# Input split moved into the square-root chain, GpSimd order, late norm statistics, wider dummy products and a new load order in a conditioned transformer block

### What is the reference?

```python
ada = (silu(cond_BD) @ Wada.T + bada).reshape(Bs, 1, 6, Cx)
gamma1, gamma2, scale1, scale2, shift1, shift2 = [ada[:, :, i, :] for i in range(6)]

def attn(xin):                      # H = 16 heads, D = 16
    qkv = (xin @ Wqkv.T + concat([q_bias, 0, v_bias])).reshape(Bs, Lx, 3, H, D)
    q, k, v = ...                   # by head
    sm = exp(minimum(scale_mul_log, log(100.0)))
    qn = q / maximum(norm(q, axis=-1), 1e-12) * sm
    kn = k / maximum(norm(k, axis=-1), 1e-12)
    p = softmax(einsum('bhqd,bhkd->bhqk', qn, kn) + attn_bias)
    return einsum('bhqk,bhkd->bhqd', p, v) ... @ Wproj.T + bproj

x = x + attn(_ln(x) * (scale1 + 1.0) + shift1) * gamma1
h = gelu_tanh((_ln(x) * (scale2 + 1.0) + shift2) @ Wfc1.T + bfc1)     # 1024 hidden
x = x + (h @ Wfc2.T + bfc2) * gamma2
```

### What does the change do?

The split of the modulated input (`split_xm`) moves from behind the query normalisation into the square-root chain (`between`), beside `o_low`. GpSimd waits for the normalised queries before it normalises the next input, and adds the value bias after it. The second norm's statistics move to rounds 4 to 7, with one square root for pairs 2 to 5 after round 7. Statistics of inputs 4 to 7 (`stats_x(2)`), the normalisation and transposition of pair 2 and its modulation move ahead of round 0. The two weights of the multilayer stage are split with semaphores of their own: the first beside rounds 1 to 4 (its remainder a round later), the second in rounds 5, 6 and 7. VectorE's rounds are written out instead of looped. The dummies become 10 and 11 products of 512 columns instead of 18 and 20 of 128. Half of the first modulation weights moves to the other load queue, and the third part of x is loaded earlier.

```diff
--- before.py
+++ after.py
@@ -22,7 +22,7 @@
 W_PARTS = 4
-WARM = (18, 20)
+WARM = (10, 11)
 W_PART = HID * KT // W_PARTS
@@ -232,16 +232,17 @@
             load_x(0)
+            sp.dma_start(wada[:, :, 3 * C:4 * C], wada_in[:, :, 3 * C:4 * C]).then_inc(l_ada, 16)
             sp.dma_start(wq_raw[:, :, 0:2 * C], wqkv_in[:, :, 0:2 * C]).then_inc(l_qk, 16)
...
             sp.dma_start(wq_raw[:, :, 2 * C:], wqkv_in[:, :, 2 * C:]).then_inc(l_v, 16)
+            load_x(2)
+            sp.dma_start(wada[:, :, 4 * C:], wada_in[:, :, 4 * C:]).then_inc(l_ada2, 16)
             sp.dma_start(row[:, 0:ROW_QB], rows[0:ROW_QB].partition_broadcast(P)).then_inc(l_row, 16)
-            sp.dma_start(wada[:, :, 4 * C:], wada_in[:, :, 4 * C:]).then_inc(l_ada2, 16)
             sp.dma_start(wada[:, :, 0:2 * C], wada_in[:, :, 0:2 * C]).then_inc(l_gada, 16)
             sp.dma_start(bada_row[:, :], bada_rows.partition_broadcast(B)).then_inc(l_bada, 16)
-            load_x(2)
             sp.dma_start(wp_raw[:, :, :], wprojT.rearrange("(k p) n -> p k n", p=P)).then_inc(l_proj, 16)
@@ -273,7 +274,7 @@
             act.dma_start(col[:, :], cols).then_inc(l_col, 16)
-            act.dma_start(wada[:, :, 2 * C:4 * C], wada_in[:, :, 2 * C:4 * C]).then_inc(l_ada, 16)
+            act.dma_start(wada[:, :, 2 * C:3 * C], wada_in[:, :, 2 * C:3 * C]).then_inc(l_ada, 16)
             act.dma_start(cst[:, :], consts).then_inc(l_cst, 16)
@@ -343,13 +344,11 @@
-            def part_high(at):
-
-                act.wait_ge(l_fc1, 16)
-                act.wait_ge(l_fc2, 16)
-                part = bass.ds(at.times(W_PART, -W_PART), W_PART)
-                for raw, hi, lo in w_split:
-                    nc.scalar.activation(hi[:, part], raw[:, part], ACT.Copy).then_inc(w_hi_part.sem, 1)
+            def part_high(w, part, done):
+
+                raw, hi, lo = w_split[w]
+                part = bass.ds(part, W_PART)
+                nc.scalar.activation(hi[:, part], raw[:, part], ACT.Copy).then_inc(done, 1)
@@ -365,16 +364,16 @@
                 exps(at, 1, 1, general)
+                if split:
+                    part_high(0, at.times(W_PART, -W_PART), w1_hi_part)
                 if stage < 3:
...
                         qk_high(after, b)
-                if stage == 0:
-                    modulate(at.ahead(2), 0, t_done, xm_ready)
+                if stage < 2:
+                    squares(at.ahead(2), 0)
                 if stage == 3:
...
                 o_high(at, 0)
-                if stage < 2:
-                    squares(at.ahead(2), 0)
                 if stage < 1.5:
@@ -383,8 +382,9 @@
                     gelus(zero(), (1, 2))
-                if split:
-                    part_high(at)
+                if 1 < stage < 3:
+                    for part in ((0, 1) if stage == 1.5 else (2, 3)):
+                        part_high(1, part * W_PART, w2_hi_part)
                 values_out(at, 1)
@@ -430,6 +432,7 @@
                 squares(zero(1), 1)
+                modulate(zero(2), 0, t_done, xm_ready)
                 act.wait_ge(s_mod2, 1)
@@ -496,25 +499,35 @@
+            def part_low(w, part, done):
+
+                raw, hi, lo = w_split[w]
+                part = bass.ds(part, W_PART)
+                sub(lo[:, part], raw[:, part], hi[:, part]).then_inc(done, 1)
+
             def body(at, general, stage):
...
                     v_pad(at, 1)
+                if 0.5 < stage < 2:
+                    pool.wait_ge(w1_hi_part, at.times(1, -1))
+                    part_low(0, at.times(W_PART, -2 * W_PART), w1_lo_part)
                 if general:
...
                 if stage < 3:
-                    v_pad(at.ahead(1), 0)
+                    qkn_ready.wait(pool, at.ahead(1))
                 if stage < 1:
...
                     normalise(at.ahead(3))
+                if stage < 3:
+                    v_pad(at.ahead(1), 0)
                 if stage > 0:
                     residual(at.ahead(-1), 0, y_ready, g_ready, x1_ready)
-                if 0 < stage < 1.5:
-                    part = bass.ds(at.times(W_PART, -W_PART), W_PART)
-                    for n, (raw, hi, lo) in enumerate(w_split):
-                        w_hi_part.wait(pool, at, n - 1)
-                        sub(lo[:, part], raw[:, part], hi[:, part]).then_inc(w_lo_part.sem, 1)
+                if stage >= 2:
+                    for part in ((0, 1) if stage == 2 else (2, 3)):
+                        pool.wait_ge(w2_hi_part, part + 1)
+                        part_low(1, part * W_PART, w2_lo_part)
@@ -559,6 +572,7 @@
             def phases(general):
+                qkn_ready.wait(pool, zero())
                 for b in range(2):
@@ -740,48 +744,52 @@
-            def body(at, stage):
-
-                after, before = at.ahead(1), at.ahead(-1)
-                if stage < 3:
+            def body(n, look):
+
+                at, after, before = zero(n), zero(n + 1), zero(n - 1)
+                if n < NPAIR - 1:
                     link(norm_sums(after, 1))
-                if 1 <= stage < 3:
-                    x1_ready.wait(dve, at.ahead(-2))
-                    link(stats(at.ahead(-2), 1))
-                if stage > 0:
+                if look:
+                    x1_ready.wait(dve, zero(look[0]))
+                    link(stats(zero(look[0]), 1))
+                if n > 0:
                     divide(before, 1)
-                if stage < 3:
-                    factors = {0: (0, 4, 8), 0.5: (0, 8, B), 1.5: (1, 0, 8), 2: (1, 8, 10)}.get(stage)
-                    norms(None, factors, s_rstd1 if stage < 1 else None, (lambda: o_low(before, 1)) if stage > 0 else None)
+
+                def between():
+
+                    if n > 0:
+                        o_low(before, 1)
+                    if n < NPAIR - 1:
+                        v_done.wait(dve, after)
+                    if n < NPAIR - 2:
+                        split_xm(zero(n + 2), xm_ready, xm_hi_ready, xm_lo_ready)
+                    elif n == NPAIR - 2:
+                        split_xm(zero(), m_xm, m_hi, m_lo)
+
+                if n < NPAIR - 1:
+                    factors = {1: (0, 8, B), NPAIR - 3: (1, 0, 4)}.get(n)
+                    norms(None, factors, s_rstd1 if n == 1 else None, between)
                     for b in range(2):
...
                 else:
-                    o_low(before, 1)
-                if stage == 0:
-                    t_done.wait(dve, zero(1))
-                    normalise(zero(2), 0, xhat_ready)
+                    between()
+                if n == 0:
                     stats_x(3)
-                if stage < 2:
-                    if stage > 0:
-                        v_done.wait(dve, after)
-                    split_xm(at.ahead(2), xm_ready, xm_hi_ready, xm_lo_ready)
-                elif stage == 2:
-                    v_done.wait(dve, after)
-                    split_xm(zero(), m_xm, m_hi, m_lo)
-                if stage > 0:
+                if n > 0:
                     proj_out(before)
                 divide(at, 0)
-                if stage == 1.5:
-                    normalise2(zero())
-                elif stage == 2:
-                    normalise2(zero(1))
-                if stage < 3:
+                if n in (NPAIR - 3, NPAIR - 2):
+                    normalise2(zero(n - NPAIR + 3))
+                if n < NPAIR - 1:
                     qk_low(after, 0)
                 o_low(at, 0)
-                if stage < 3:
+                if n < NPAIR - 1:
                     qk_low(after, 1)
-                if stage < 2:
-                    norm_sums(at.ahead(2), 0)
+                if n < NPAIR - 2:
+                    norm_sums(zero(n + 2), 0)
+                for other in look[1:]:
+                    x1_ready.wait(dve, zero(other))
+                    link(stats(zero(other), 1))
@@ -823,7 +831,9 @@
             stats_x(1)
-            link(rstds(0, 2, 4))
+            stats_x(2)
+            link(rstds(0, 2, 8))
+            dve.sem_inc(s_rstd1, 1)
             t_done.wait(dve, zero())
@@ -833,6 +843,8 @@
             split_xm(zero(1), xm_ready, xm_hi_ready, xm_lo_ready)
+            t_done.wait(dve, zero(1))
+            normalise(zero(2), 0, xhat_ready)
             modulation(1, s_ada2, s_mod2)
@@ -840,15 +852,16 @@
             norm_sums(zero(1), 0)
-            stats_x(2)
-
-            body(zero(), 0)
+
+            body(0, ())
             stats_x(4)
-            body(zero(1), 0.5)
-            looped(lambda at: body(at, 1), 3, NPAIR - 3)
-            body(zero(NPAIR - 3), 1.5)
-            body(zero(NPAIR - 2), 2)
-            body(zero(NPAIR - 1), 3)
+            for n in range(1, NPAIR - 4):
+                body(n, ())
+            body(NPAIR - 4, (0,))
+            body(NPAIR - 3, (1,))
+            body(NPAIR - 2, (2, 3))
+            body(NPAIR - 1, (4, 5))
+            link(rstds(1, 4, 12))
@@ -906,10 +919,10 @@
             mlp(zero(), True, True)
-            late_stats(NPAIR - 3, NPAIR - 2)
```

(28 more changed lines are left out.)

### What does the profiler show before the change?

One profiled execution on the slowest core, in us unless ns is written; L12 is line 12 of the kernel. 1 busy time (PEld: TensorE's weight loads), 2 busy tenths in 40 slices (PEclk: granted clock), 3 DMA queues, 4 the chain that ended last, 5 costly groups with the idle time before them and its releaser, 6 DMA issues.

```text
span 251.0 us, 6240 instructions
## 1 busy us (share of the span) xinstructions
PE 220.9 (88%) x2268; PEld 201.2 (80%) x2268; DVE 190.3 (76%) x506; ACT 135.5 (54%) x311; POOL 99.5 (40%) x93
## 2 busy tenths in 40 slices
PE   6999955988879888797898767999999999999993
PEld 6887744877667676677778656999999999999993
DVE  5667997879998898998999625559865669955475
ACT  2414675476887768877787567362424344343400
POOL 3222213017545475454413330084353718081653
PEclk9999997799999999999999999999999999999999
DMA  6998072000000000006200000000101010101102
GB/s 230 317 353 303 7 256 83 0 3 1 0 0 0 0 0 3 0 0 245 94 0 3 3 1 3 0 3 1 42 0 42 0 42 0 42 0 44 42 3 86
DMA packets 8805, 14.12 MB, mean 56 GB/s; under 512 B 672, under 2 KB 6720, under 8 KB 8656
## 3 DMA queue, kind: packets, MB, share of 16 engines
q1 hardware_dynamic: 8224, 13.25, 15.3%
q10 hardware_dynamic: 560, 0.62, 0.8%
HBM read 11.73 MB, written 2.13 MB: 55 GB/s over the span
## 4 chain that ended last, share of the span: by engine, by line
PE 61%; DVE 22%; ACT 6%; issue 6%; DMA 2%; ACTq 1%; DVEq 0%
PE bank L948 45%; PE bank L1010 4%; PE bank L981 2%; PE bank L1018 2%; DVE n L688 2%; ACT xm L286 2%; DMA wada<-in_wadaT 2%; PE bank L1116 2%; PE bank L938 2%; DVE xhat L668 2%; ACT sq L292 1%; PE bank L995 1%; PE bank L1110 1%; DVE stat L640 1%; DVE o L727 1%
## 5 line engine op out<-in xcount | busy, mean ns | idle before, releaser
L342 ACT ACTIVATE prob<-bank,col 128x256 f32<-128x256 f32 x64 | 26.7, 472 | 45.2 <-PE bank L948 45.1
L450 POOL TENSOR_TENSOR hid_lo<-prob,hid_hi 128x512 fp32r<-128x512 f32 x16 | 20.9, 1320 | 51.9 <-DVE hid_hi L860 51.9
L948 PE MATMUL bank<-xm_hi,w_hi 128*128 128x256 f32 x128 | 36.6, 286 | 1.2 <-ACT wada L318 1.2
L948 PE MATMUL bank<-w_hi,hid_hi 128*128 128x256 f32 x128 | 36.2, 283 | 0.0
L948 PE MATMUL bank<-xm_hi,w_lo 128*128 128x256 f32 x128 | 36.1, 282 | 0.0
L948 PE MATMUL bank<-xm_lo,w_hi 128*128 128x256 f32 x128 | 36.0, 282 | 0.0
L948 PE MATMUL bank<-w_hi,hid_lo 128*128 128x256 f32 x128 | 35.8, 279 | 0.0
L948 PE MATMUL bank<-w_lo,hid_hi 128*128 128x256 f32 x128 | 35.8, 279 | 0.0
L468 POOL TENSOR_TENSOR vm<-vst,row 128x256 f32<-128x256 f32 x16 | 11.8, 740 | 49.8 <-PE bank L1010 42.6
L948 PE MATMUL bank<-wq_hi,xm_hi 128*128 128x512 f32 (+1 forms) x64 | 24.3, 380 | 6.1 <-issue 3.6
L286 ACT ACTIVATE xm<-bank,mod 128x128 f32<-128x128 f32 x64 | 24.1, 467 | 5.5 <-PE bank L938 5.5
(11 more groups left out here) (128 smaller groups left out, 574.8 us busy)
## 6 DMA issues: line engine op xcount, KB each, us to landing
gam<-gammas_scratch SPq DMA_DIRECT2D x4, 512.0 KB, 5.4
gam<-gammas_scratch SPq DMA_DIRECT2D x1, 2048.0 KB, 6.9
out<-xs SPq DMA_DIRECT2D x7, 256.0 KB, 2.2
xs<-in_x SPq DMA_DIRECT2D x3, 512.0 KB, 9.7
wada<-in_wadaT SPq DMA_DIRECT2D x2, 512.0 KB, 8.7
w_raw<-in_wfc1T SPq DMA_DIRECT2D x1, 1024.0 KB, 10.7
gam<-in_wfc2T SPq DMA_DIRECT2D x1, 1024.0 KB, 12.8
xs<-in_x SPq DMA_DIRECT2D x2, 256.0 KB, 4.9
```

What stands on the lines that cost most here:

```text
L342: last = nc.scalar.activation(hid[:, n, :], b_h[u][:, t * TOK:(t + 1) * TOK], ACT.Gelu_apprx_tanh, bias=col[:, COL_B1 + n:COL_B1 + n + 1])
L450: return nc.gpsimd.tensor_tensor(dst, whole, hi.bitcast(f32), ALU.subtract)
L948: last = nc.tensor.matmul(dst, a, w, start=start and n == 0, stop=stop and n == len(steps) - 1)
```

### How fast was the old version?

| | before |
|---|---|
| time, median of 3 runs | 254.85 us (253.87 to 255.02) |
| the profiled execution's own time | 253.13 us |
| its span | 251.0 us |
| granted clock of TensorE, mean | 0.984 |
| TensorE busy | 220.9 us (88%) |
| VectorE busy | 190.3 us (76%) |
| ScalarE busy | 135.5 us (54%) |
| GpSimd busy | 99.5 us (40%) |
| chain of work that ended last | PE 61%, DVE 22%, ACT 6%, issue 6% |

### What was predicted before the run?

The prediction bounded each round's gain by TensorE's idle time, 1.9 us in a stretch of 15. Rounds, start and last round summed to 254.85 - 7.5 - 3.0 + 2.2 = 246.5 us, between 242.5 and 251.5.

### What happened to the run time?

Change in run time: -5.0%.

| | before | after |
|---|---|---|
| time, median of 4 runs each | 254.94 us | 241.75 us (241.59 to 242.95) |
| ratio | | 0.9495, 95% interval 0.9448 to 0.9542 |
| the profiled execution's own time | 253.13 us | 241.59 us |
| its span | 251.0 us | 239.8 us |
| TensorE, VectorE, ScalarE, GpSimd busy | 220.9, 190.3, 135.5, 99.5 us | 217.7, 178.7, 135.9, 100.4 us |

A forecast was written before the change was run, and what follows sets the result against it.

The forecast's parts named there:

- the start, put at 3 us: At the start, four inputs' statistics (1.38 us), an aggregation and the 1.44 us wait for the modulated input leave: -3 us.
- The wide dummies, put at 0: At the start, the wider dummies were to take about the time of the old ones: 0.
- Rounds, put at 7.5 us: In the attention rounds, 1.5 us was taken from each of rounds 1 to 5: -7.5 us.
- TensorE's idle time, 1.9 us in a stretch of 15: In the attention rounds, bound on what a round can give: 15 - 13.10 = 1.9 us.
- the split, 1.5 us less of VectorE's time: In the rounds, the input split inside the chain, before GpSimd starts, was to take about 1.5 us less in all.
- second and third: Statistics (last copy 0.99 us) leave rounds 2 and 3; two weight parts (0.67 us each) leave ahead of the value copy.
- The late statistics, put at 2.2 us of cost: Last round: statistics and a square root, about 3 us, precede the hidden splits; one more statistics falls in idle time: +2.2.

### Why the prediction missed, although its direction was right

**The main cause.** The kernel became 13.2 us faster (254.94 to 241.75 us, ratio 0.9495) by two things of similar weight. One is the start up to round 1, 6.3 us in the traces: with pair 2 prepared ahead of round 0, TensorE no longer waits for it and no longer falls to half clock there. With that preparation alone put back, the kernel took 245.86 us and lost 5.09 us up to round 1. The other is rounds 2 to 6, 7.9 us: the weight parts, the statistics, and the split together with a free GpSimd, put back one after the other, each made rounds 2 and 3 longer, by amounts that add up to the old lengths. The last round gave 3.0 us back.

**The step that failed: the start, put at 3 us, gained 6.3.** The prediction added up the operations and the wait that leave (1.38 us of statistics and an aggregation, 1.44 us of waiting on VectorE) and left out what TensorE does behind such waits. Before, it stood still for 2.50 us (for the normalised queries) and for 2.56 us (for the split of pair 2) in round 0, and behind them it ran at a granted clock of 0.56 and 0.50, where 0.50 is the lower level of 1.2 GHz: products of 512 columns came 0.43 us apart, after the change 0.23. The six large products of the second half of a pair's queries and keys took 2.36 us before (46.63 to 48.99) and 1.48 after (39.49 to 40.97). From the query normalisation of round 0 to that of round 1, TensorE's idle time shrank from 3.99 to 1.80 us and its busy time from 15.11 to 13.01, while its mean clock rose from 0.82 to 1.00. So about 2.1 us of the missing 3.3 are the clock; about 1.2 are the dummies, told next; what remains is about the size that the prediction gave. With only the preparation of pair 2 put back into round 0, the kernel needed 54.94 us up to round 1 against 49.85, close to the 56.15 of the kernel before. "TensorE: Matmul & The Clock Gate" of the Trainium skill, in "Part 1: The HAM clock gate", says that the array's clock is halved when it was not busy and given back when it works; the trace of that kernel agrees, with 0.50 behind 4.50 us of idleness where the changed kernel has 1.00.

**The wide dummies, put at 0, gained too.** The prediction compared how long the dummies themselves last and not how fast the products behind them run. The products from the first query product to the transposes behind the values took 5.62 us in the trace before and 4.45 after, 1.2 less. With only the old dummies put back they took 6.91, and the first query normalisation came at 24.98 us instead of 22.96, since the first query products ran 0.43 us apart instead of 0.23. In the timed runs this difference (243.85 against 241.75 us, ratios 0.953 and 0.9495 with overlapping intervals) isn't clear of noise. The rest of the start's first 1.52 us is the hold of GpSimd, 0.84 us: two operations of the first chain took 0.63 and 0.65 us before and 0.22 and 0.23 after. The first query product itself came 0.5 us later.

**Rounds, put at 7.5 us, gained 7.9 from round 2 to round 6.** The size was near, the shares weren't. The prediction bounded a round by TensorE's idle time, 1.9 us in a stretch of 15. Rounds 2 and 3 of the trace before, of 15.16 and 15.63 us, held 2.26 and 2.39 us of it and gained 1.86 and 2.33; afterwards TensorE was busy 14.51 of 15 us. But the prediction led with the split, 1.5 us less of VectorE's time. Putting the split alone back behind the query normalisation costs nothing (241.44 us), though its remainder stretches to 1.57 us; with GpSimd also free the two rounds lose 0.38 and 0.70 us. More came from what the prediction named second and third. Both weight parts put back ahead of the copy of the values cost 0.90 and 1.05 us, of which in round 3 only 0.43 are the copy and the divide behind it, and the rest is GpSimd's subtraction beside the chain; the statistics put back cost 0.57 and 0.55. These three add up to the length of the old rounds within 0.03 us, in part by luck.

**What the hold of GpSimd does.** In the changed kernel GpSimd waits for the normalised queries. The split inside the chain of small square-root operations needs this: with the split there and GpSimd free, the kernel took 246.14 us, because the last two small operations of the chain took 0.66 and 0.93 us instead of 0.23 and 0.19, beside GpSimd's bias addition and normalisation. The "GPSIMD Engine Reference" of the Trainium skill (section 8, "Key points") says that GpSimd meets VectorE at the SBUF interfaces when VectorE reads two SBUF inputs or runs in a two-port mode. The traces agree in kind: these two operations, each of two inputs in SBUF, stretch, while the query normalisation, which takes one of its inputs from PSUM, keeps its 1.29 us with GpSimd at work beside it.

**The late statistics, put at 2.2 us of cost, cost more than they earn.** The stretch behind round 6 grew by 2.97 us, from 23.76 to 26.73. The statistics themselves are about 1.5 of this: three other kernels with the late statistics took 25.24 to 25.26 us here. The other 1.5 is a fall of the clock that those three don't have at this place. (The hidden splits before had also ended only 0.6 us ahead of the product that takes them, 156.74 and 157.32, where the prediction reckoned with about a microsecond.) In the changed kernel's trace the clock falls between 132 and 136 us:

```profile
128.00:132.00 4.00, 2.11 (x25) 1.57 (x17) 2.54 (x9) 2.14 (x6) 0.23 (x1) 0.99 0.02 4
132.00:136.00 4.00, 4.00 (x62) 3.50 (x62) 0.69 (x1) 1.22 (x3) 1.60 (x2) 0.58 0.00 0
```

With only the preparation of pair 2 put back into round 0, TensorE is as idle at this place, and the clock stays, behind this stretch too (1.00 from 138 to 142 us):

```profile
134.00:138.00 4.00, 2.12 (x18) 1.82 (x18) 1.69 (x7) 1.88 (x5) 0.00 (x0) 1.00 0.02 4
```

So why it falls in the one and not in the other stays open. With the statistics back in rounds 2 to 6 the stretch took 22.79 us and had no fall, rounds 2 to 6 lost 1.8 us together, and the kernel took 239.36 us, 2.4 less. Of this gain about 0.7 us is the place of the statistics and about 1.5 the clock. The prediction had the sign of its term, and missed that it outweighs what the early rounds gain.

**What stays open.** The terms of the traces sum to 11.2 us, the medians differ by 13.2. The profiled execution of before took 253.13 us, 1.8 less than its median, that of after 241.59, near its median of 241.75. Why the other executions of the kernel before were longer no trace shows. With the 11.2 us alone the time would have been inside the range, so that it fell below it rests on both, the start and these 2 us. The load order was not tried by itself, nor were the earlier statistics of inputs 4 to 7, which stood ahead of the queries that TensorE's first wait of 2.50 us was for; nor was the loop of VectorE written out.

### What carries over to other kernels?

Where TensorE waits (for 2.50, 2.56 and 4.50 us in the cases here), price the wait twice: as idle time and as the products behind it at half clock. Of the 4.29 us gained between rounds 0 and 1, 2.10 were the clock. Before an operation is moved out of a contended place, ask whether its stretched time is what the next engine waits for: the split, stretched by 0.9 us, cost nothing, while two operations of 0.2 us at the end of a chain, stretched to 0.66 and 0.93, cost all of it. And test the parts of a compound change one by one after it has won: with one part of this one undone the kernel was 2.4 us faster. Before that difference is put down to the part, look whether the clock fell in one of the two traces and not in the other: about 1.5 us of it were that.

### What was unexpected of the hardware?

- A very small VectorE operation can pay far more than its length beside GpSimd: 32 elements a partition took 0.93 us instead of 0.19, and in the kernel before a copy of 4 elements a partition took 0.99 us in one round and 0.17 in another.
- At the start of the program the granted clock in the records and the pace of the products part. With the old dummies the records say 1.00 over 18 to 20 us, while products of 512 columns come 0.43 us apart, the pace that goes with 0.50 at 40 to 46 us in the run with the late preparation. The mean clock of 0.974 after against 0.984 before therefore doesn't say that the changed kernel spent more time at the lower level. The stretch of the run with the old dummies:

```profile
18.00:20.00 2.00, 2.00 (x6) 1.54 (x6) 1.43 (x4) 0.60 (x1) 0.00 (x0) 1.00 1.07 392
```
